# Attention with a mixture of experts on one core: expert rows kept once and gathered by GpSimd, the integer indices made on VectorE, the first weights split on ScalarE and VectorE

### What does this kernel compute?

```python
x = x + attention(layernorm(x), ctx, ctx)            # 16 heads of 16
x2d = layernorm(x).reshape(3200, 256)
logits = x2d @ router_w.T + router_b
vals, idx = top_k(logits, 2)
gates = softmax(vals)
pos = place of each (token, choice) within its expert, counted in order of tokens
kept = pos < 500
gates = where(kept, gates / (sum of kept gates + 1e-9), 0)
packed[expert * 500 + pos] = x2d[token]              # rows of an expert, the rest zero
h = gelu(packed[e] @ w1[e] + b1[e])                  # 500 x 1024
expert_out = h @ w2[e] + b2[e]                       # 500 x 256
out[token] = sum over the two choices of gate * expert_out[slot]
x = x + out
```

### What was edited?

- The normalized row of a token is stored once, by a plain DMA of ScalarE's queue, in `token_rows` (row 0 is zero). ScalarE's copy of the row into a second place is gone.
- Only the gate and the token number (2 numbers) are scattered, into `tag_table`, of which 8000 rows of 8 bytes are zeroed before the first step instead of 8000 rows of 1032 bytes in the first six steps.
- In the expert part SyncE loads an expert's tags twice: once ahead, as `index_in`, and once as before. VectorE turns the token numbers into integers (`index`), and GpSimd gathers the rows from `token_rows` with four indirect DMAs of 125 rows for each expert. Rows of an expert are now laid over partitions as `(r t)` instead of `(t r)`.
- VectorE makes the integer `token` for the addition of the outputs as well; GpSimd's two instructions and two drains there are gone. GpSimd has one tiny addition before each group of indirect DMAs, which signals that the index was seen.
- The first expert's weights are split at the start of the expert part, the high parts by ScalarE and the low parts by VectorE, instead of in step 36 of the attention part by VectorE and GpSimd (one low part at the start of the expert part).

```diff
...
@@ -84,7 +82,8 @@
-    packed = nc.dram_tensor("packed", [SLOTS + EXPERTS * TOKENS, DX], F32, kind="Internal").ap()
+    tag_table = nc.dram_tensor("tag_table", [SLOTS + EXPERTS * TOKENS, 2], F32, kind="Internal").ap()
+    token_rows = nc.dram_tensor("token_rows", [1 + TOKENS, D], F32, kind="Internal").ap()
...
@@ -474,17 +474,16 @@
                         b = st.buf("gate")
-                        st.after("xn2b", "gate")
...
                         for k in range(2):
-                            pool.wait_ge(s_zero, 16 * ZERO_DMAS)
+                            pool.wait_ge(s_zero, 32)
                             nc.gpsimd.indirect_dma_start(
-                                packed, bass.IndirectOffsetOnAxis(ap=scatter_row[b][:, k:k + 1].bitcast(U32), axis=0),
-                                xn2[b][:, k, :], None).then_inc(s_scatter[b], 16)
+                                tag_table, bass.IndirectOffsetOnAxis(ap=scatter_row[b][:, k:k + 1].bitcast(U32), axis=0),
+                                tag[b][:, k, :], None).then_inc(s_scatter[b], 16)
@@ -506,17 +505,15 @@
                             pool.wait_ge(s_scatter[b], (n if st.i is None else st.i + n) * 32)
+                            pool.wait_ge(s_stored[b], (n if st.i is None else st.i + n) * 16)
                         row = x1[:, bass.ds(st.row("output"), 1), :].rearrange("p o d -> p (o d)")
-                        normalized(xn2[b][:, 0, 0:D], row, mv2[b], rstd2[b], "xn2")
+                        normalized(xn2[b][:], row, mv2[b], rstd2[b], "xn2")
...
                         pool.drain()
-                    if st.i is None and st.base == SPLIT_AT:
-                        pool.wait_ge(T["w1h"], 1)
-                        nc.gpsimd.tensor_tensor(first_part(1), first_raw(0), first_part(0).bitcast(F32), ALU.subtract).then_inc(T["w1l"], 1)
@@ -557,8 +554,8 @@
-                empty = packed[0:SLOTS, :].rearrange("(p r) d -> p (r d)", p=ZERO_PARTS).rearrange("p (c r n) -> p c r n", c=ZERO_DMAS, r=ZERO_REPEATS)
-                ZERO_STEPS = 6
+                act.dma_start(tag_table[0:SLOTS, :].rearrange("(p r) c -> p (r c)", p=ZERO_PARTS), zeros[0:ZERO_PARTS, :]).then_inc(s_zero, 16)
+                act.dma_start(token_rows[0:1, :].rearrange("o (p n) -> (o p) n", p=2), zeros[0:2, :]).then_inc(s_zero, 16)
@@ -590,7 +587,7 @@
                         b = st.buf("route")
-                        nc.scalar.activation(xn2[b][:, 1, 0:D], xn2[b][:, 0, 0:D], ACT.Copy).then_inc(S["xn2b"], 1)
+                        act.dma_start(token_rows[bass.ds(st.row("route") * TOK + 1, TOK), :], xn2[b][:]).then_inc(s_stored[b], 16)
@@ -608,10 +605,6 @@
-                    if st.i is None and st.base < ZERO_STEPS:
-                        for c in range(st.base * ZERO_DMAS // ZERO_STEPS, (st.base + 1) * ZERO_DMAS // ZERO_STEPS):
-                            act.dma_start(empty[:, c], zeros[0:ZERO_PARTS, :].unsqueeze(1).to_broadcast([ZERO_PARTS, ZERO_REPEATS, ZERO_COLS])).then_inc(s_zero, 16)
...
@@ -718,7 +711,7 @@
                         st.after("inverse", "route")
-                        nc.vector.tensor_tensor(xn2[b][:, :, D:D + 1], weight[b][:].unsqueeze(2),
+                        nc.vector.tensor_tensor(tag[b][:, :, 0:1], weight[b][:].unsqueeze(2),
@@ -775,13 +768,6 @@
                             nc.vector.memset(part, value).then_inc(s_late, 1)
-                    if st.i is None and st.base == SPLIT_AT:
-                        dve.wait_ge(S[f"score{CHUNKS - 1}"], BATCH)
-                        dve.wait_ge(s_w1_in[0], 32)
-                        nc.vector.tensor_copy(first_part(0), first_raw(0)).then_inc(T["w1h"], 1)
-                        dve.wait_ge(s_w2_in[0], 32)
-                        nc.vector.tensor_copy(first_part(2), first_raw(1)).then_inc(T["w2h"], 1)
...
@@ -1020,7 +1006,10 @@
         rows_in = bufs("rows_in", [ROWS, RT, D], n=2)
-        tags = bufs("tags", [ROWS, RT, DX - D], n=2)
+        tags = bufs("tags", [ROWS, RT, 2], n=2)
+        index_in = bufs("index_in", [ROWS, RT, 2], n=2)
+        held = sb("held", [ROWS, 4])
+        index = bufs("index", [ROWS, RT], I32, n=2)
...
@@ -1119,13 +1107,15 @@
-                def load_rows(x):
-                    if not x.there(0):
-                        return
-                    p, n = x.e % 2, x.value(x.e)
-                    x.after("rows_ps1", -2)
-                    src = packed[bass.ds(n * CAPACITY, CAPACITY), 0:D].rearrange("(t r) d -> r t d", r=ROWS)
-                    sp.dma_start(rows_in[p][:], src).then_inc(s_rows_in[p], 16)
+                def table_of(n):
+                    return tag_table[bass.ds(n * CAPACITY, CAPACITY), :].rearrange("(r t) d -> r t d", t=RT)
+                def load_index(x):
+                    if not x.there(1):
+                        return
+                    p, n = (x.e + 1) % 2, x.value(x.e + 1)
+                    x.after("index", -1)
+                    sp.dma_start(index_in[p][:], table_of(n)).then_inc(s_index_in[p], 16)
@@ -1133,11 +1123,11 @@
                     x.after("token", -2)
-                    src = packed[bass.ds(n * CAPACITY, CAPACITY), D:DX].rearrange("(t r) d -> r t d", r=ROWS)
-                    sp.dma_start(tags[p][:], src).then_inc(s_tags_in[p], 16)
+                    sp.dma_start(tags[p][:], table_of(n)).then_inc(s_tags_in[p], 16)
...
                 def step(x):
-                    load_rows(x)
+                    if x.e > 0:
+                        load_index(x)
@@ -1145,6 +1135,8 @@
                     sp.wait_ge(s_scatter[b], 32 * batch_rows)
+                for ahead in range(2):
+                    load_index(Expert(sp, ahead - 1, None, {}))
@@ -1159,7 +1151,7 @@
                     p = (x.e + 1) % 2
-                    x.after_dma(s_rows_in, 1, 16)
+                    x.after_dma(s_rows_in, 1, 16 * RT)
@@ -1249,6 +1241,9 @@
+                for layer, (arrived, high) in enumerate(((s_w1_in[0], "w1h"), (s_w2_in[0], "w2h"))):
+                    act.wait_ge(arrived, 32)
+                    nc.scalar.activation(first_part(2 * layer), first_raw(layer), ACT.Copy).then_inc(T[high], 1)
@@ -1294,8 +1289,23 @@
                     nc.vector.scalar_tensor_tensor(spare[p][:], number, 0.0, spare_row[:], ALU.is_equal, ALU.mult).then_inc(T["spare"], 1)
+                    x.after("spare", -1)
+                    x.after("token_seen", -2)
+                    x.after_dma(s_added, -3, 16 * RT)
+                    nc.vector.tensor_tensor(token[p][:], spare[p][:], number, ALU.add).then_inc(T["token"], 1)
+                def index_of(x, ahead):
+                    if not x.there(ahead):
+                        return
+                    p = (x.e + ahead) % 2
+                    x.after_dma(s_index_in, ahead, 16)
+                    x.after("index_seen", ahead - 1)
+                    x.after_dma(s_rows_in, ahead - 2, 16 * RT)
+                    nc.vector.tensor_copy(index[p][:], index_in[p][:, :, 1]).then_inc(T["index"], 1)
...
                 def step(x):
+                    index_of(x, 1)
@@ -1317,6 +1327,10 @@
+                index_of(Expert(dve, -1, None, {}), 1)
+                for layer, (high, low) in enumerate((("w1h", "w1l"), ("w2h", "w2l"))):
+                    dve.wait_ge(T[high], 1)
+                    nc.vector.tensor_tensor(first_part(2 * layer + 1), first_raw(layer), first_part(2 * layer).bitcast(F32), ALU.subtract).then_inc(T[low], 1)
@@ -1331,25 +1345,41 @@
                         x.after(f"gated{t}", -1)
-                    x.after("spare", -1)
-                    nc.gpsimd.tensor_tensor(token_f[p][:], spare[p][:], tags[p][:, :, 1], ALU.add).then_inc(T["token"], 1)
-                    pool.drain()
-                    nc.gpsimd.tensor_copy(token[p][:], token_f[p][:])
-                    pool.drain()
+                    x.after("token", -1)
+                    nc.gpsimd.tensor_tensor(held[:, 1:2], held[:, 2:3], held[:, 3:4], ALU.add).then_inc(T["token_seen"], 1)
...
+                def gather_rows(x):
+                    if not x.there(1):
+                        return
+                    p = (x.e + 1) % 2
+                    x.after("rows_ps1", -1)
+                    x.after("index", 1)
+                    nc.gpsimd.tensor_tensor(held[:, 0:1], held[:, 2:3], held[:, 3:4], ALU.add).then_inc(T["index_seen"], 1)
+                    for t in range(RT):
+                        nc.gpsimd.indirect_dma_start(rows_in[p][:, t, :], None, token_rows,
+                                                     bass.IndirectOffsetOnAxis(ap=index[p][:, t:t + 1].bitcast(U32), axis=0)).then_inc(s_rows_in[p], 16)
+                def step(x):
+                    gather_rows(x)
+                    add_rows(x)
+                nc.gpsimd.memset(held[:], 0.0)
+                pool.drain()
+                for b in range(NB):
+                    pool.wait_ge(s_stored[b], 16 * len(range(b, BATCH, NB)))
+                gather_rows(Expert(pool, -1, None, {}))
...
```

(26 more changed lines are left out.)

### What does the profiler show before the change?

How to read it: one execution, slowest core, us unless ns; L and a number is a source line. 1 busy time by engine, 2 the same in 40 slices (tenths; PEclk the granted TensorE clock), 3 DMA queues, 4 the chain that set the end, 5 groups by cost and what they waited for, 6 DMA issues and landing times. The chain is left out here.

```text
span 1087.8 us, 24845 instructions
## 1 busy us (share of the span) xinstructions
PE 936.0 (86%) x8740; PEld 833.4 (77%) x8740; DVE 641.9 (59%) x1663; ACT 595.0 (55%) x1346; POOL 552.5 (51%) x641
## 2 busy tenths in 40 slices
PE   2535689999999999999979882499999999999993
PEld 1535578888888888888868761398999998999992
DVE  3223357777777777767756753265765665665741
ACT  1403457767677677676756550255555555555551
POOL 4722336667676676666663335204543344543345
PEclk9757889999999999999998995699999999999997
DMA  4455455566566565665673310525565455565433
GB/s 151 138 159 142 130 153 158 142 157 159 135 158 149 147 160 137 158 155 138 159 189 93 82 29 27 141 98 125 140 158 141 120 144 142 141 158 136 120 63 38
DMA packets 126286, 143.30 MB, mean 132 GB/s; under 512 B 45523, under 2 KB 103815, under 8 KB 126244
## 3 DMA queue, kind: packets, MB, share of 16 engines
q1 hardware_dynamic: 91036, 119.02, 40.5%
q0 software_dynamic: 31168, 15.48, 9.1%
q10 hardware_dynamic: 4040, 8.26, 2.1%
HBM read 60.24 MB, written 26.84 MB: 80 GB/s over the span
## 5 line engine op out<-in xcount | busy, mean ns | idle before, releaser
L649 DVE TENSOR_REDUCE neg_max<-peak_ps 100x1 f32<-100x362 f32 x512 | 264.4, 529 | 194.5 <-PE peak_ps L860 188.9
L536 ACT ACTIVATE probs<-score_ps 120x400 f32<-120x400 f32 (+1 forms) x384 | 194.5, 509 | 111.3 <-PE score_ps L840 107.4
L860 PE MATMUL peak_ps<-k_all,q_stack 96*100 96x362 f32 x512 | 188.2, 375 | 23.6 <-DMA k_all<-k_all 16.8
L840 PE MATMUL score_ps<-q_stack,k_all 128*120 128x200 f32 (+1 forms) x768 | 158.2, 289 | 35.0 <-DMA q_stack<-neg_max_t 33.7
L1243 ACT ACTIVATE hidden<-hid_ps,b_sb 128x500 f32<-128x500 f32 x128 | 86.7, 678 | 158.9 <-PE hid_ps L1182 144.7
L840 PEld LDWEIGHTS score_ps<-q_stack,k_all 128*120 128x120 f32 (+1 forms) x768 | 124.3, 188 | 59.3 <-issue 32.1
L1340 POOL DMA_INDIRECT out_x<-rows_out,token x64 | 144.2, 2254 | 29.0 <-issue 29.0
L860 PEld LDWEIGHTS peak_ps<-k_all,q_stack 96*100 96x100 f32 x512 | 89.0, 176 | 31.9 <-DMA k_all<-k_all 17.5
L1335 POOL TENSOR_TENSOR token_f<-spare,tags 125x4 f32<-125x4 f32 x16 | 10.4, 652 | 196.2 <-ACT rows_out L1233 191.8
L1302 DVE TENSOR_TENSOR hid_l<-hidden,hid_h 128x500 fp32r<-128x500 f32 x128 | 86.3, 675 | 36.3 <-ACT hid_h L1245 35.1
L883 PE MATMUL pv_ps<-probs,v_ones 120*32 120x100 f32 (+1 forms) x3072 | 94.9, 257 | 0.0
(11 more groups left out here) (145 smaller groups left out, 2100.5 us busy)
## 6 DMA issues: line engine op xcount, KB each, us to landing
x_all<-in_w SPq DMA_DIRECT2D x16, 1024.0 KB, 6.1
w_raw<-in_w SPq DMA_DIRECT2D x16, 1024.0 KB, 5.4
q_stack<-q_hl SPq DMA_DIRECT2D x256, 50.0 KB, 2.7
ctx_in<-in_ctx_t SPq DMA_DIRECT2D x32, 362.0 KB, 5.2
k_all<-k_h SPq DMA_DIRECT2D x128, 90.5 KB, 2.5
k_all<-k_l SPq DMA_DIRECT2D x128, 90.5 KB, 2.1
k_all<-k_all SPq DMA_DIRECT2D x64, 181.0 KB, 2.6
packed<-zeros ACTq DMA_DIRECT2D x8, 1007.8 KB
```

What stands on the lines that cost most here:

```text
L536: nc.scalar.activation(probs[u % RING][0:n, :], score_ps[u % 2][0:n, 0:4 * TOK], ACT.Exp).then_inc(S[f"exp{u}"], 1)
L649: nc.vector.tensor_reduce(neg_max[b][:, h:h + 1], peak_bank(b, h + (h > 1))[0:TOK, 0:KEYS_EVEN], AXIS_X, ALU.max, negate=True).then_inc(S[ ...
L840: last = mm(score_ps[u % 2][0:n, at:at + 2 * TOK], k_stack[b][:, p, t, k0:k0 + n], q_stack[b][:, p, t, :, :].rearrange("p e t -> p (e t)") ...
L860: mm(peak_bank(b, h + (h > 1))[0:TOK, 0:KEYS_EVEN], q_stack[b][0:PART_ROWS, p, t, e, :], k_stack[b][0:PART_ROWS, p, t, :], start=True, sto ...
```

### What were the times without the change?

| what | value |
|---|---|
| median of 3 runs | 1087.52 us (1085.76 to 1093.68) |
| the profiled execution, its own time | 1089.6 us |
| its span in the trace | 1087.8 us, mean granted clock 0.932 |
| busy: PE, PEld | 936.0 us (86%), 833.4 us (77%) |
| busy: DVE, ACT, POOL | 641.9, 595.0, 552.5 us |
| PE busy, 54 to 600 us | 487.7 of 546 us |
| PE busy, 660 to 680 us | 1.9 of 20 us, granted clock 0.50 |
| PE busy, 700 to 1088 us | 367.2 of 388 us, granted clock 0.98 |
| zero rows written (`packed<-zeros`) | 8 transfers of 1007.8 KB |
| `k_all<-k_all`, 181 KB, to landing, 0 to 160 us | 4.5 us |
| the same, 200 to 360 us | 2.6 us |
| POOL DMA_INDIRECT `out_x<-rows_out` | x64, mean 2254 ns |
| POOL DMA_INDIRECT `packed<-xn` | x64, mean 1033 ns |

### Did it help?

The edit saved 3.0% of the run time.

The changed kernel takes 1060.34 us (median of 4 runs, 1053.33 to 1061.15); the kernel before takes 1090.6 us beside it (median of 4, 1085.76 to 1095.55). The ratio is 0.9699, 95% interval 0.9644 to 0.9753: 3.0% faster. The profiled execution took 1061.15 us, with a span of 1059.2 us. Of all executions behind this document one, of 1097.47 us, ran in a slower state of the chip and is left out.

The account below looks back on a forecast made before the run. TensorE was taken as bound by its own work and the stacking transfers up to about 680 us, then nearly always busy in the expert loop. The sum was 1087.5 - 3.5 - 3 - 2.5 + 2 = 1080.5 us, range 1067 to 1104.

Parts of the forecast that it names:

- The start, forecast at -3 us: First steps: without 8 MB of zero rows, the 181 KB stacking transfer, 4.5 us there against 2.6 later, gains 3 us.
- The last scatter 5.5 us earlier: End of attention part: without GpSimd's 4.50 us split and the vector engine's casts, the last scatter is issued 5.5 us earlier.
- The rows 4 us later by tag load, index and gathers: Handover: tag load, index copy and four gathers, about 12 us, replace a 7.9 us direct load: 4 us more.
- the 2 us gained for the second expert: Handover: earlier loads of the second expert's weights save 2 us.
- The handover with the second expert: From attention to expert part: earlier last scatter, later rows and earlier second-expert weight loads together give -3.5 us.
- The loop at +2 us: Expert loop: gathers beside weight loads can cost 1 to 2 us per expert; earlier scatters, no direct loads: +2 us overall.
- the strongest case for the other side: Expert loop: gathers delay each weight load by 1.7 us, 15 times, giving 1104 us; slower by over 1% had chance 0.26.
- The end at -2.5 us: Kernel end: integer conversion and two drains behind the wait ending at 1072.87, for scatters they delayed, go: -2.5 us.

### Why was the prediction wrong?

**The main cause.** The gain comes from the first 175 us: the change no longer zeroes 8.26 MB of row table there. Those writes, from 125 partitions, held up the small transfers that stack the attention operands, and the queues that issue them. With the writes put back into the changed kernel, into a table that nothing reads, it took 1103.1 us instead of 1060.3: 42.8 us. The traces agree: the fifth batch row's maxima were issued at 175.62 us before and at 132.71 us after, and at 174.21 us with the writes back.

**The start, forecast at -3 us, was -43 us. This is the step that failed.** It was sized by the time to landing of one kind of transfer, 4.5 us against 2.6. That leaves out that SyncE, which issues all of them in order, was held at the issue itself. From 27 us to the maxima of the fifth row its queue has 148 issues, of 0.59 us each as a rule; before, 41 of them took over 1 us, after the change 4, and with the writes put back 40. The queue spent 36.9 us more on issuing before than after, nearly the whole lead, and had little room for that, as it is issuing for about five sixths of this time in both kernels. That each late transfer stops more of a pipeline that is not full yet is the likely reason for the rest; it was not tried. The profile before had the sign: PE busy for only two to six tenths in the first five slices, while the DMA engines moved as many GB/s as in the full pipeline. By parts: half the zeros in the kernel before gave 13.5 us; the same writes from 128 partitions instead of 125 cost the changed kernel 27 us instead of 43; and the kernel before with its 8.26 MB written from 128 partitions, in five writes, took 1066.9 us instead of 1093.3. SyncE's issues of over 1 us went down with it: 18, 15 and 17 in these three. Pieces of 8192 bytes instead of 2064 changed nothing (1102.5 us, 39 such issues). Most of the gain was to be had without the new tables.

**The last scatter 5.5 us earlier, by moving the first weight splits out of the attention part: right.** From the last layer statistics to the issue of the last scatter it was 17.0 us before (660.73 to 677.76) and is 11.4 us after (626.41 to 637.82). With the splits put back it was 16.5 us, and the kernel took 5.5 us more (1065.8 against 1060.3).

**The rows 4 us later by tag load, index and gathers: right in kind, too small, and the 2 us gained for the second expert were not there.** From the last scatter to the first product it was 16.3 us and is 23.3, so 7 us. A gather of 125 rows took 1.21 us, as estimated, but the first took 3.10 and the addition before it 2.06 beside VectorE's subtractions of 2048 columns. It is not shown that this cost anything: with the splits moved back into the attention part, and so VectorE idle at that time, the last gather was issued 3.2 us sooner behind the last scatter, and the rows came no sooner (19.7 us against 19.9). The second expert lost 3 us, with 2.77 us of TensorE's time on its late gather. With direct loads of other rows in place of the gathers the kernel took 1052.3 us, 8.0 us less; in the traces 5.8 us lie at the handover and 2.2 in the second expert, but the two traces also differ by 3.7 us ahead of that, where the kernels are the same. The handover with the second expert was forecast at -3.5 us and is about +4.

**The loop at +2 us: right in sign, its size unsettled, and no sign that the gathers make it.** From the weight load of expert 2 to that of expert 15 it took 302.0 us before and takes 305.1, 3.1 more. But the same loop took 306.6 to 312.2 us in the traces of four other kernels that differ only in the zero writes at the start, and 306.9 with direct loads in place of the gathers. In the strongest case for the other side each weight load came 1.7 us late by the gathers. The first-layer weights of the 14 experts from 2 to 15 were in use 7.3 us after their issue on average, before and after, so that was not there; but where the loop took 312.2 us it was 8.0. What delays them by so different amounts is open.

**The end at -2.5 us: right in kind.** From the weight load of expert 15 to the end it is 65.3 us instead of 67.1, a gain of 1.8.

**What stays open.** Between batch rows 4 and 27 (counted from 0) the changed kernel is slower by 5.6 us, 0.24 per row, and from there to the last statistics by 3.0; what costs that (VectorE's longer busy time, the store that ScalarE's queue issues) was not tried. How much of the 43 us goes by the held issues and how much by the late landings was not separated. How it divides between bytes and spread is only known roughly: the kernel with writes from 128 partitions took from 1079 to 1091 us, and lost 5.7 us more in the loop than the changed kernel did in its trace.

### What carries over to other kernels?

Bulk writes with no deadline that share the DMA engines with a pipeline's small dependent transfers can cost far more than a mean busy share suggests; here they did while the pipeline filled. Price them by leaving them out, and look at how long the other queues' issues take beside them. Lay a large transfer over 128 partitions, not 125: that was worth some 15 us here. One write in a step instead of pairs came with the best of these results, but was not tried by itself. When several small terms and one large unknown stand in a sum, look first at the stage where the bound engine is half idle and say what it waits for; here that stage held more than the whole gain, and the rest of the change cost 10 to 13 us net (1103.1 us with the writes put back, against 1092.6 before in the same rounds, and 42.8 less 30.3).

### What did the runs show of the hardware?

- Writes from 125 partitions ran at 118 to 119 GB/s with a mean busy share of 0.33 of the 16 DMA engines, and held ScalarE's queue for 52.9 us over seven writes of 1.03 MB. In the pipeline they held SyncE's queue as well: 41 of 148 issues took over 1 us, against 4 without them. The Trainium skill, page "DMA: Bandwidth & Descriptors", section "Why a DMA increments its semaphore by 16 and not by 1", states that a transfer issued by SyncE or ScalarE runs on the largest number of engines, at most 16, that divides the slowest dimension of both sides; for 125 that is 5, and 5/16 is 0.31. The trace agrees with its share of 0.33; it doesn't name the engines. By the same rule 128 partitions use all 16, and with them a write of 1.65 MB landed in 8.0 us (some 206 GB/s, among other traffic).
- The piece size made no difference: 8192 bytes gave 1102.5 us and 2064 bytes 1103.1.
- A plain indirect gather of 125 rows of 1 KB keeps GpSimd for 1.21 us, an indirect addition of as many rows for 1.98. Beside VectorE's subtractions of 2048 columns the same gather took 3.10 us and a GpSimd addition of one column 2.06 (beside the end of a ScalarE copy too), against 1.25 and 0.19 in the kernel where both were idle at that time.
- In the kernel before, the granted clock was 0.64 between 60 and 120 us, while TensorE was busy for 31.9 of 60 us; in the changed kernel it was 0.92, busy for 50.6. So part of the work of the slow start was done at the lower of the clock's two levels (1.2 GHz).
